# First attention: each of GpSimd's four additions of the value products as two operations of half the columns

### Which function is being tuned?

```python
q, k, v = (... heads of 16 ...)(layernorm(x) @ w.T + b)        # 16 heads
scores = einsum('bhid,bhjd->bhij', q, k) / sqrt(16)
attn_mask = (abs(i - j) <= 2) | (i == 0) | (j == 0)
scores = where(attn_mask, scores, -1e9) + pos_bias(i - j)
scores = where(scores < 0, -1e9, scores)
ctx = einsum('bhij,bhjd->bhid', softmax(scores), v)
x = x + ctx @ wo.T + bo
```

### What was edited?

Each of the four additions in `sums` is issued as two, over columns 0 to 255 and 256 to 511. The two halves of an addition follow each other without a wait; the wait on GpSimd's own semaphore stands behind the pair.

```diff
                 pool.wait_ge(pv_act, 4 * b + 2 * c + 2)
                 wait(pool, o_ps, 2 * b)
-                ch.then(pool.tensor_tensor(pv[:, c, 0:2, :], pv[:, c, 0:2, :], pv[:, c, 2:4, :], ALU.add))
-                ch.then(pool.tensor_tensor(pv[:, c, 0:2, :], pv[:, c, 0:2, :], pv[:, c, 4:6, :], ALU.add))
-                ch.then(pool.tensor_tensor(pv[:, c, 0, :], pv[:, c, 0, :], pv[:, c, 1, :], ALU.add))
-                pool.tensor_tensor(cT[:, c, :], pv[:, c, 0, :], pv[:, c, 6, :], ALU.add).then_inc(ctx_ok, 1)
+                for half in (slice(0, SEQ // 2), slice(SEQ // 2, SEQ)):
+                    ch.mark(pool.tensor_tensor(pv[:, c, 0:2, half], pv[:, c, 0:2, half], pv[:, c, 2:4, half], ALU.add))
+                ch.settle()
+                for half in (slice(0, SEQ // 2), slice(SEQ // 2, SEQ)):
+                    ch.mark(pool.tensor_tensor(pv[:, c, 0:2, half], pv[:, c, 0:2, half], pv[:, c, 4:6, half], ALU.add))
+                ch.settle()
+                for half in (slice(0, SEQ // 2), slice(SEQ // 2, SEQ)):
+                    ch.mark(pool.tensor_tensor(pv[:, c, 0, half], pv[:, c, 0, half], pv[:, c, 1, half], ALU.add))
+                ch.settle()
+                ch.mark(pool.tensor_tensor(cT[:, c, 0:SEQ // 2], pv[:, c, 0, 0:SEQ // 2], pv[:, c, 6, 0:SEQ // 2], ALU.add))
+                pool.tensor_tensor(cT[:, c, SEQ // 2:], pv[:, c, 0, SEQ // 2:], pv[:, c, 6, SEQ // 2:], ALU.add).then_inc(ctx_ok, 1)
```

### What does the profiler show before the change?

How to read it: one execution, slowest core, us unless ns; L and a number is a source line. 1 busy time by engine, 2 the same in 40 slices (tenths; PEclk the granted TensorE clock), 3 DMA queues, 4 the chain that set the end, 5 groups by cost and what they waited for, 6 DMA issues and landing times. The chain is left out here.

```text
span 2775.6 us, 38333 instructions
## 1 busy us (share of the span) xinstructions
PE 2467.2 (89%) x14146; PEld 1563.9 (56%) x14146; DVE 1491.1 (54%) x3735; ACT 950.6 (34%) x1630; POOL 851.6 (31%) x781
## 2 busy tenths in 40 slices
PE   6889999649999996659999999999997658999998
PEld 3444444436666664326666666666664655666665
DVE  5999999822222223646677766776673462222221
ACT  4555555411010100204555545554444450110100
POOL 2556666631111111033423333232411161111111
PEclk9999999869999998859999999999999558999999
DMA  9000001032332323285566666667550742332321
GB/s 270 16 27 34 33 34 36 31 114 93 110 116 97 131 93 113 71 144 93 102 121 108 111 113 119 111 103 116 92 93 24 253 171 74 113 109 96 123 93 51
DMA packets 224166, 274.23 MB, mean 99 GB/s; under 512 B 20679, under 2 KB 203717, under 8 KB 224018
## 3 DMA queue, kind: packets, MB, share of 16 engines
q1 hardware_dynamic: 206790, 236.21, 35.4%
q0 software_dynamic: 12592, 33.26, 3.3%
q10 hardware_dynamic: 4636, 2.79, 0.4%
HBM read 180.04 MB, written 92.67 MB: 98 GB/s over the span
## 5 line engine op out<-in xcount | busy, mean ns | idle before, releaser
L1952 DVE TENSOR_REDUCE b_mneg<-b_p_s 128x1 f32<-128x512 f32 (+3 forms) x1024 | 416.8, 483 | 58.4 <-PE b_p_s L2124 58.4
L1826 ACT ACTIVATE b_pt<-b_p_t 128x512 f32<-128x512 f32 (+1 forms) x512 | 339.7, 703 | 252.6 <-PE b_p_t L2136 252.6
L2123 PE MATMUL b_p_s<-b_ks,b_qs 96*128 96x512 bf16 (+3 forms) x1024 | 241.8, 311 | 23.8 <-DMA b_ks<-parts 23.8
L2135 PE MATMUL b_p_t<-b_qs,b_ks 99*128 99x512 bf16 (+3 forms) x1024 | 232.2, 301 | 7.9 <-ACT b_pt L1826 7.1
L1010 PE MATMUL m_p_h<-m_xeT,m_w 128*128 128x512 f32 x512 | 225.0, 598 | 4.6 <-DMA m_w<-in_L_ffn_w 4.6
L1019 PE MATMUL m_p_y<-m_w,m_hT 128*128 128x256 f32 x1024 | 225.0, 380 | 1.5 <-issue 0.8
L1461 PE MATMUL n_p_y<-n_w,n_hT 128*128 128x256 f32 x1024 | 225.0, 380 | 1.5 <-issue 0.8
L1452 PE MATMUL n_p_h<-n_xeT,n_w 128*128 128x512 f32 x512 | 224.6, 597 | 0.9 <-DVE n_xeT L1346 0.9
L1019 PEld LDWEIGHTS m_p_y<-m_w,m_hT 128*128 128x128 f32 x1024 | 193.2, 190 | 30.9 <-issue 5.3
L1461 PEld LDWEIGHTS n_p_y<-n_w,n_hT 128*128 128x128 f32 x1024 | 193.2, 190 | 30.9 <-issue 5.2
L2124 PE MATMUL b_p_s<-b_mask_s,b_ident_b 128*128 128x128 bf16 x1024 | 192.7, 225 | 0.0
(11 more groups left out here) (388 smaller groups left out, 4465.9 us busy)
## 6 DMA issues: line engine op xcount, KB each, us to landing
m_w<-in_L_ffn_w SPq DMA_DIRECT2D x32, 1024.0 KB, 8.6
n_w<-in_L_ffn_w SPq DMA_DIRECT2D x32, 1024.0 KB, 8.5
parts<-b_qp SPq DMA_DIRECT2D x16, 1536.0 KB, 6.0
b_qs<-parts SPq DMA_DIRECT2D x192, 128.0 KB, 4.6
b_ks<-parts SPq DMA_DIRECT2D x192, 128.0 KB, 7.3
rows<-a_zero SPq DMA_DIRECT2D x16, 520.0 KB, 11.8
m_xe<-rows SPq DMA_DIRECT2D x16, 520.0 KB, 3.5
n_xe<-rows SPq DMA_DIRECT2D x16, 520.0 KB, 3.5
```

The costliest lines, as they stand in the source:

```text
L1826: nc.scalar.activation(pt[:, g, lo:hi], p_t[:, :, :].rearrange("p a n -> p (a n)")[:, lo:hi], ACT.Exp).then_inc(exp_ev, 1)
L1952: red = lambda i, src: V.tensor_reduce(to(i), src, AX.X, ALU.max, negate=True)
L2123: mm(p_s[:, m, lo:hi], query(i), keys(i), start=True, stop=False, skip_group_check=True)
L2135: mm(p_t[:, bank, lo:lo + SEQ - j * P], key(j), queries(j), start=True, stop=False, skip_group_check=True)
```

### What were the times without the change?

| what | value |
|---|---|
| time, median of 3 runs (lowest, highest) | 2783.81 us (2783.43, 2785.92) |
| profiled execution: time, span | 2777.32 us, 2775.6 us |
| busy over the span: TensorE, VectorE, ScalarE, GpSimd | 89%, 54%, 34%, 31% |
| VectorE busy in slices 2 to 6 of 40 (69.4 us each) | 90% or more |

### What did the forecast say?

VectorE was taken to set the pace in the first attention, busy 48.12 of 50 us. About 1.1 us gained per batch, part returned, left 0.4 net; times 16 batches, 6.4 us off 2783.81 gave 2777 us, between 2766 and 2792.

### Did it help?

Change in run time: -0.78%.

| | before | after |
|---|---|---|
| time, median (lowest, highest) | 2783.82 us (2783.43, 2785.92) | 2760.13 us (2757.93, 2762.68) |
| ratio, 95% interval | | 0.9922 (0.991 to 0.9934) |
| profiled execution: time, span | 2777.32, 2775.6 us | 2757.93, 2756.2 us |
| last TensorE operation of the first attention | 581.85 us | 560.38 us |

The kernel became 23.7 us faster, and the first attention alone ends 21.5 us sooner. The GpSimd lines L284 to L287 became L285, L288, L291 and the two single lines L293 and L294.

The account below looks back on a forecast made before the run.

Parts of the forecast that it names:

- What the change acts on: First attention stage: VectorE operations wait for the GpSimd operation in flight; a scale-and-add takes 1,396 ns, L105 1,049 ns.
- The turn at the half: GpSimd's split additions: a stalled VectorE operation gets through at the end of a half, freeing L485 about 1 us sooner.
- the way to slower: Between halves VectorE gets no turn; pairs 0.2 us longer, 0.6 to 0.8 us per batch, about 2795 us; slower: chance 0.24.
- The direct gain: Layer-norm shifts L485 and L567: L485 free about 1 us sooner, L567 waiting for L285's second half; together 1.1 us per batch.
- the price: GpSimd's chains: four more dispatches each, about 0.18 us per operation, some 0.7 us per chain, which its idle time can hold.
- what was to be lost again: Softmax sums (L536, L538): VectorE arrives earlier while L287's halves still run, and may stall some 0.5 us there.
- I take 0.4 us net per batch: First attention: what is left of about 1.1 us per batch after part returns; times 16 batches, 6.4 us.

### Why was the prediction right in its mechanism and wrong in its size?

The prediction forecast 2777 us, between 2766 and 2792; the kernel takes 2760.13 us. The direction held, the size did not.

- **What the change acts on: right.** The prediction said that small VectorE operations, such as the shift of the layer norm (which it calls a scale-and-add; the kernel multiplies), last over 1 us because they wait for the GpSimd addition in flight. With the additions cut to 4 columns, their number and waits left as they were, those operations took 162 to 170 ns and the kernel 2719.46 us against 2782.72. In the kernel before, the shift L485 ended at 232.98 us and GpSimd's L285 at 232.96. The Trainium skill states such a rule in "SBUF — State Buffer", section "SBUF: two separate sides": VectorE and GpSimd share a port pair, the first to start holds it for its whole instruction, and a VectorE operation with two SBUF inputs needs it against a GpSimd operation that reads SBUF. The trace agrees: the shift, with two SBUF inputs, ended 0.02 us after the GpSimd addition.
- **The turn at the half: right.** It took VectorE to get through at the end of a half, and named as the way to slower that without a semaphore between the halves it might not. It does: after the change the same shift (now L492) ended at 192.80 us, the first half of GpSimd's second addition at 192.78.
- **The direct gain and the price: right.** About 1.1 us per batch were to come at the two shifts (L485 and L567). Over the 16 batches they took 10.8 and 6.1 us less, 1.06 us per batch. An extra GpSimd operation was priced at about 0.18 us (the times it is worked out from give 0.17); GpSimd was busy 21.6 us more over 129 more instructions, 0.17 us each.
- **The failed step: what was to be lost again, and so "I take 0.4 us net per batch".** The prediction took about 0.5 us per batch off the gain at the softmax sums and their normalisation (L536 and L538), reached earlier while GpSimd's last halves still run. Over the 16 batches the normalisation took 4.2 us more, but the sums took 3.1 us less, so 1.1 us came back, 0.07 us per batch. Its figure of 0.4 holds some 0.2 us more for the layer-norm statistics under the other chain (L102 to L108). There the long multiplication (L105) took about 5 us less and another one (L107) about 8 more, others were shorter again, and the whole group stayed within 1 us of what it was. VectorE's busy time in the stage fell by 15.5 us, 0.97 us per batch.
- **The missing term: the wait for TensorE.** The prediction counted only operations of VectorE and put its waits at nothing. Of the 21.5 us by which the stage shrank, 6.0 are idle time of VectorE: 9.7 us less waiting for the broadcast probabilities, 3.0 us more for GpSimd's last half, and 0.7 us more, net, elsewhere. Most of the wait for the broadcast came from TensorE's clock. In one step before, TensorE idled 1.59 us before the row sums, which wait for the softmax behind the stalls, and then ran at 1.2 GHz for about 7 us, through the broadcast. Softmax that comes sooner cuts the idle time, from 18.1 to 6.7 us between 60 and 560 us. Five idle matmuls (their result is not used) put there in the kernel before, with no VectorE or GpSimd operation touched, made it 0.27% faster (0.9973, 0.996 to 0.9986) at a granted clock of 1.00 from 100 to 400 us, and the wait fell from 12.7 to 5.2 us. The trace of the kernel before had shown both, a wait of 1.57 us at VectorE's first product and eight broadcast matmuls that took 1.91 us instead of 1.14, and the sum left them out.

**The main cause** of the gain: the halves in the chain c = 1, the one of a batch's two chains of additions that lies under the softmax, and with it under the two shifts. With them alone the kernel took 2760.01 us (0.9916), all of the gain. With the halves in the chain c = 0 alone, which lies under the layer-norm statistics, it was slower, 2795.72 us (1.0045, 1.0031 to 1.0059), so the gains of the two do not add. That loss was mostly the clock: with the idle matmuls beside it, that kernel came to 0.9979, where the matmuls alone give 0.9973.

How the 23.7 us divide between stalls and clock is read from the trace (15.5 us of VectorE's busy time, 6.0 us of its idle time) and not settled by a run: with the idle matmuls the whole change took 2766.28 us, slower than without, because the matmuls cost TensorE time in front of the row sums. Of the two kernels with idle matmuls, the one with the halves has 12.0 us less of VectorE's busy time in the first attention (492.69 against 504.70 us), of which 6.3 us reach the end of that stage. Why VectorE's stalls come out as they do in chain c = 0 stays open.

### What carries over to other kernels?

When a tiny VectorE operation on SBUF lasts a microsecond, lay its end against the end of GpSimd's operation: if they agree, it has waited for that operation. Here, splitting the GpSimd operation in two without a semaphore between the halves brought one such stall from 1,155 to 307 ns and the next from 1,396 to 1,120, for 0.17 us of GpSimd time per extra operation. Split the GpSimd work that lies under the path, not all of it, and see which operation meets which half afterwards. And follow the freed time to the engine that waits for it: here TensorE idled behind the stalls, and they were paid a second time in its clock.

### What did the runs show of the hardware that was not expected?

- The hold works both ways. After the change GpSimd's first routing operation (L301, 128 x 4) took 535 ns instead of 230 between 100 and 400 us. In one step it starts at 197.00 us under the softmax normalisation on VectorE (L545), which ends at 197.44, and ends itself at 197.53.
- Not every VectorE operation waits. While GpSimd's L285 ran (230.59 to 232.96 us in the kernel before), a reciprocal on 128 x 4 took 0.17 us, a reduction from SBUF 0.22 us, a product with one input in PSUM 0.22 us and a comparison and multiplication with constants on 128 x 1 0.15 us; the layer-norm shift with two SBUF inputs was held. With one SBUF input, L105's multiplication on 128 x 4 was held too, until L287 ended.
- More work on TensorE, five matmuls with an unused result in each step, made the kernel 0.27% faster, and the granted clock from 100 to 400 us rose from 0.94 to 1.00. They fill an idle time of TensorE in front of the row sums, 1.59 us in the step shown.
